# Second layer's attention: v on its own semaphore, first maxima at the end of their step, k's parts made earlier

## The diff under test

The load of v gets semaphores of its own (v_in), on which the weighted sum waits in its first step; the maxima, and the high parts on ACT, then wait for the twelve placing transfers only. On PE, DVE and in ORDER, the maxima of step 0 move from behind the first scores to the end of the step. For k, the sum moves from step 0 to step 3 of the unit before, the high part from step 2 to the end of step 0, the low part from step 3 to step 1, ahead of q's low part.

```diff
--- before.py
+++ after.py
@@ -1901,7 +1901,8 @@
         ps_o = psum(f"d{l}_ps_o")
 
         qk_in = [S(f"qk_in{g}") for g in range(GROUPS)]
-        LOADS = 1 + len(SLOTS_OF) * GH
+        v_in = [S(f"v_in{g}") for g in range(GROUPS)]
+        LOADS = len(SLOTS_OF) * GH
         m_in = [S(f"m_in{g}") for g in range(GROUPS)]
         out_out = S("out_out")
 
@@ -1966,7 +1967,7 @@
 
             return 1 if qb == 0 else 2 if qb == 1 else GH
 
-        ORDER = [((7, "q8"), (LEAD, 0), (5, "z"), (1, "turn")),
+        ORDER = [((7, "q8"), (5, "z"), (1, "turn"), (LEAD, 0)),
                  ((LEAD, 0), (5, "ka"), (LEAD, 1), (5, "kb"), (7, "k8")),
                  ((LEAD, 0), (LEAD, 1), (LEAD, 2), (LEAD, 3), (-1, "out")),
                  ((LEAD, 0), (LEAD, 1), (LEAD, 2), (LEAD, 3))]
@@ -2025,7 +2026,7 @@
                     u = GROUPS * b + g
                     wait(sp, pv, TPB * (u - GROUPS + 1))
                     sp.dma_start(v[:, g], v_view[bass.ds(b, 1), :, :, g * GH:(g + 1) * GH, :].rearrange(
-                        "o p t h c -> (o p) t (h c)")).then_inc(qk_in[g], 16)
+                        "o p t h c -> (o p) t (h c)")).then_inc(v_in[g], 16)
 
                 def place(b, offset):
 
@@ -2122,20 +2123,21 @@
                     nb, g, kb, n, u = at(b, offset)
                     _, fg, fu = unit_at(b, offset, 4)
                     side = (fg + 1) % 2
-                    if kb == 0 and inside(fu, UNITS):
-
-                        pool.wait_ge(drained, item(b, offset + 1 - TPB, "kb")[0] + 1)
-                        wait(pool, k_lo, fu)
-                        pool.tensor_tensor(k_sum[:, :], k_mixed[:, 0, :], k_mixed[:, 1, :], ALU.add
-                                           ).then_inc(summed, 1)
+                    ku = unit_at(b, offset, 5)[2]
+                    if kb == 1 and inside(fu, UNITS):
+                        pool.wait_ge(k_hi, fu + 1)
+                        pool.tensor_tensor(parts[:, side, K_LO], k_sum[:, :], parts[:, side, K_HI], ALU.subtract
+                                           ).then_inc(k_lo, 1)
                     if kb == 2 and inside(fu, UNITS):
                         pool.wait_ge(q_hi, fu + 1)
                         pool.tensor_tensor(parts[:, side, Q_LO], q_sum[:, :], parts[:, side, Q_HI], ALU.subtract
                                            ).then_inc(q_lo, 1)
-                    if kb == 3 and inside(fu, UNITS):
-                        pool.wait_ge(k_hi, fu + 1)
-                        pool.tensor_tensor(parts[:, side, K_LO], k_sum[:, :], parts[:, side, K_HI], ALU.subtract
-                                           ).then_inc(k_lo, 1)
+                    if kb == 3 and inside(ku, UNITS):
+
+                        pool.wait_ge(drained, item(b, offset - 2, "kb")[0] + 1)
+                        wait(pool, k_lo, ku)
+                        pool.tensor_tensor(k_sum[:, :], k_mixed[:, 0, :], k_mixed[:, 1, :], ALU.add
+                                           ).then_inc(summed, 1)
                     xb, xg, xu = unit_at(b, offset, 6)
                     if kb == 0 and xg == 0 and inside(xu, UNITS):
                         for i in range(2):
@@ -2197,11 +2199,6 @@
                         if inside(eu, UNITS):
                             act.wait_ge(qk_in[eg], 16 * LOADS * (eb + 1))
                         act.activation(parts[:, side, Q_HI], q_sum[:, :], ACT.Copy).then_inc(q_hi, 1)
-                    if kb == 2 and inside(fu, UNITS):
-                        act.wait_ge(summed, fu + 1)
-                        if inside(eu, UNITS):
-                            act.wait_ge(qk_in[eg], 16 * LOADS * (eb + 1))
-                        act.activation(parts[:, side, K_HI], k_sum[:, :], ACT.Copy).then_inc(k_hi, 1)
                     xb, xg, xu = unit_at(b, offset, 7)
                     if kb == 3 and xg == 0 and inside(xu, UNITS):
                         act.wait_ge(drained, item(b, offset - 2, "k8")[0] + 2)
@@ -2212,6 +2209,11 @@
                             act.activation(x_parts[:, X_HI[i], :], x_made[:, i, :], ACT.Copy).then_inc(x_hi, 1)
                     for i in range(scores - scores // 2, scores):
                         weigh(b, offset, i)
+                    if kb == 0 and inside(fu, UNITS):
+                        act.wait_ge(summed, fu + 1)
+                        if inside(eu, UNITS):
+                            act.wait_ge(qk_in[eg], 16 * LOADS * (eb + 1))
+                        act.activation(parts[:, side, K_HI], k_sum[:, :], ACT.Copy).then_inc(k_hi, 1)
                     if kb == LAG - 1 and inside(u - 1, UNITS):
 
                         act.wait_ge(pv, TPB * u)
@@ -2318,10 +2320,9 @@
                     kb = at(b, offset)[2]
                     if kb == 0:
                         leave_x(b, offset, 0, "q8")
-                    largest(b, offset, 0)
-                    if kb == 0:
                         mix_z(b, offset)
                         leave_m(b, offset)
+                    largest(b, offset, 0)
                     if kb == 1:
                         mix_k(b, offset, "ka")
                     largest(b, offset, 1)
@@ -2426,6 +2427,7 @@
                         return
                     pe.wait_ge(selected, n + 1)
                     if kb == 0:
+                        pe.wait_ge(v_in[g], 16 * (nb + 1))
                         wait(pe, o_copied, u)
                     for h in range(GH):
                         mm = pe.matmul(ps_o[32 * h:32 * h + VC, first(kb):SEQ], v[:, g, kb, h, :],
@@ -2459,7 +2461,8 @@
                     if kb == 0:
                         project_x(b, offset, "q8")
                     scores(b, offset, 0)
-                    for_maxima(b, offset, 0)
+                    if kb > 0:
+                        for_maxima(b, offset, 0)
                     if kb == 0:
                         scores(b, offset, 1)
                         project(b, offset, "z")
```

## What the kernel has to compute

```python
# per batch of 512 tokens, 16 heads of width 8, latent width L = 32
qkv = x @ c_attn_w.T + c_attn_b
q, k, v = heads of qkv
q_lat = q @ q2l_w.T + q2l_b;  k_lat = k @ kv2l_w.T + kv2l_b;  v_lat = v @ kv2l_w.T + kv2l_b
q_lat = q_lat * cos + rotate_half(q_lat) * sin
k_lat = k_lat * cos + rotate_half(k_lat) * sin
q_for_k = q_lat @ wqk_w.T + wqk_b
att = einsum('bhql,bhkl->bhqk', q_for_k, k_lat) * L ** (-0.5)
att = softmax(where(causal, att, -inf))
y_lat = einsum('bhqk,bhkl->bhql', att, v_lat)
y = (y_lat @ l2o_w.T + l2o_b) joined over heads, @ cproj_w.T + cproj_b
```

## Baseline

| what | value |
| --- | --- |
| time, median of 3 runs (lowest to highest) | 3103.1 us (3098.54 to 3104.48) |
| profiled execution: its own time, span | 3098.75 us, 3097.0 us |
| PE busy over the span | 2688.3 us (87%) |
| in the stretch 2000 to 2100 us, inside this attention: PE, DVE, ACT, POOL busy | 94.80, 76.36, 58.49, 68.63 us of 100 |
| in that stretch: granted TensorE clock, DMA share, GB/s | 1.00, 0.73, 173 |
| mask matmul of the maxima, L2382: first and last start | 1708.1 and 2573.9 us |
| one POOL subtraction for a low part (L2137), in the timeline | 1.28 us |
| placing of q's and k's parts at the start of the stage: first twelve issued from | 1695.93 us |

### One profiled run, no edit

How to read it: one execution, slowest core, us unless ns; L and a number is a source line. 1 busy time by engine, 2 the same in 40 slices (tenths; PEclk the granted TensorE clock), 3 DMA queues, 4 the chain that set the end, 5 groups by cost and what they waited for, 6 DMA issues and landing times. The chain is left out here.

```text
span 3097.0 us, 62437 instructions
## 1 busy us (share of the span) xinstructions
PE 2688.3 (87%) x15886; PEld 1832.4 (59%) x15886; DVE 1937.7 (63%) x4721; ACT 1427.8 (46%) x2253; POOL 1111.3 (36%) x1622
## 2 busy tenths in 40 slices
PE   3749999999999869999573899999999997999984
PEld 2525555455455469999561555555555555999974
DVE  2678888888888513322375777777777773333327
ACT  0316666666666612222361455556555554444431
POOL 1031111111111235540012566666676663554100
PEclk9769999999999979999755899999999998999996
DMA  6844444444444376662591777777777764777439
GB/s 221 256 95 72 69 72 68 74 71 73 70 67 74 57 263 211 211 205 68 148 310 46 176 170 174 174 173 175 174 173 175 173 165 124 227 231 223 129 94 281
DMA packets 518973, 465.60 MB, mean 150 GB/s; under 512 B 120336, under 2 KB 378224, under 8 KB 516592
## 3 DMA queue, kind: packets, MB, share of 16 engines
q1 hardware_dynamic: 473040, 396.42, 53.9%
q0 software_dynamic: 20000, 55.68, 5.1%
q10 hardware_dynamic: 25856, 12.59, 1.4%
HBM read 221.14 MB, written 115.41 MB: 109 GB/s over the span
## 5 line engine op out<-in xcount | busy, mean ns | idle before, releaser
L1539 DVE TENSOR_REDUCE d_maxima<-d_ps_m 128x1 f32<-128x512 f32 x1024 | 676.0, 687 | 106.5 <-PE d_ps_m L1612 96.1
L1504 ACT ACTIVATE d_probs<-d_ps_s 128x1024 f32<-128x1024 f32 x512 | 503.7, 1022 | 369.6 <-PE d_ps_s L1593 369.6
L2171 ACT ACTIVATE d_probs<-d_ps_s 128x512 f32<-128x512 f32 (+1 forms) x704 | 378.0, 561 | 260.3 <-PE d_ps_s L2360 259.9
L1612 PE MATMUL d_ps_m<-d_k,d_q 96*128 96x512 f32 x1024 | 397.8, 433 | 19.6 <-DVE d_ps_o L1520 19.1
L1018 PEld LDWEIGHTS c_ps_y<-c_down,c_hT 128*128 128x128 f32 x3328 | 404.8, 192 | 10.9
L1018 PE MATMUL c_ps_y<-c_down,c_hT 128*128 128x128 f32 x3328 | 405.4, 275 | 0.0
L1007 PE MATMUL c_ps_h<-c_xT,c_up 128*128 128x256 f32 x1664 | 400.6, 384 | 0.0
L2250 DVE CUSTOM_DVE_ANT_0 d_masked<-d_ps_m,mask 128x384 f32<-128x384 f32 (+1 forms) x512 | 302.7, 621 | 140.0 <-PE d_ps_m L2385 137.0
L1042 POOL DMA_INDIRECT routed<-c_y,c_tags x288 | 275.8, 957 | 288.8 <-DVE c_y L1117 215.8
L1472 POOL DMA_INDIRECT slots_in<-d_rows,d_index x128 | 124.0, 969 | 691.8 <-DMA d_rows<-xn 632.8
L1612 PEld LDWEIGHTS d_ps_m<-d_k,d_q 96*128 96x128 f32 x1024 | 196.1, 192 | 275.9 <-DVE d_maxima L1539 220.9
(11 more groups left out here) (291 smaller groups left out, 3456.2 us busy)
## 6 DMA issues: line engine op xcount, KB each, us to landing
d_qk<-d_parts SPq DMA_DIRECT2D x768, 128.0 KB
c_down<-in_down SPq DMA_DIRECT2D x152, 256.0 KB, 2.9
d_x<-d_x_parts SPq DMA_DIRECT2D x192, 128.0 KB, 2.4
c_up<-in_up SPq DMA_DIRECT2D x76, 258.0 KB, 2.8
c_up<-in_up SPq DMA_DIRECT2D x76, 256.0 KB, 2.7
c_rows<-slots_in SPq DMA_DIRECT2D x144, 132.0 KB, 2.7
d_q<-q SPq DMA_DIRECT2D x128, 128.0 KB
d_rows<-xn SPq DMA_DIRECT2D x256, 64.0 KB, 2.3
```

What stands on the lines that cost most here:

```text
L1504: act.activation(probs[:, offset % PROBS, 2 * pair:2 * pair + 2, 0:wide], pair_scores(kb, pair), ACT.Exp, scale=L.scale).then_inc(exps, 1)
L1539: dve.tensor_reduce(maxima[:, h, qb:qb + 1], ps_m[r][:, :], AX.X, ALU.max).then_inc(drained, 1)
L1612: mm = pe.matmul(bank[:, 0:wide], q[g][0:M_ROW, h, qb * P:(qb + 1) * P], k[g][0:M_ROW, h, 0:wide], start=True, stop=True)
L2171: act.activation(probs[kb][:, i * heads:(i + 1) * heads, :], ps_s[r][:, 0:heads * wide].rearrange("p (h n) -> p h n", h=heads), ACT.Exp, s ...
```

## Expected

The prediction took the issuing of SyncE's queue, 13.6 us a unit, as the bound. One 1.28 us subtraction at the start plus one or two microseconds of lead at the end made 2 to 3 us, so 3100.5 us, range 3086 to 3108.

## Timing with the edit

New time over old: 0.9979, so close to no change.

The changed kernel took 3094.97 us (median of 20 runs, 3089.62 to 3102.14) against 3102.03 us before: the ratio is 0.9979 with a 95% interval of 0.9971 to 0.9987, so 6.5 us faster (4 to 9). One execution of the kernel before, at 3490.51 us, ran in a slow state and does not enter the ratio. The forecast was 3100.5 us, with 2 to 3 us gained; the time lies in the range, the gain is 2.5 times as large as forecast.

What follows compares the result with a forecast made beforehand.

Steps and rivals of the forecast that it cites:

- That the removed wait would not pay: Mask matmuls ahead of the first maxima: TensorE's 33.7 us of waits for v turn up at other matmuls; units stay 13.6 us.
- Gain at the start, one subtraction of 1.28 us: Before the first placing: k's low part made ahead of q's saves about one 1.28 us subtraction, once.
- Gain at the end, one or two microseconds of lead: End of the stage: TensorE, freed of the wait for v, gets ahead once by one or two microseconds and keeps that.
- Delay handed back to the queue by a TensorE held at z, 19 us: Each unit: TensorE held at z passes 0.3 us to SyncE's queue, 64 x 0.3 = 19 us, 3122 us; slower given 0.09.
- Waits hidden in the queue's gaps, up to 38 us: SyncE's queue: half of 1.26 us of gaps over 60 units is hidden waiting, 38 us, 3070 us at best; faster given 0.24.

## Looking back

### Why the prediction was right about the queue and wrong about where the gain arises

**The main cause.** The change makes the kernel 6.5 us faster (ratio 0.9979, 0.9971 to 0.9987), and as far as the traces show, in the last units of the attention. Over 52 of the 64 units SyncE's queue of transfers sets the pace, and they take 715.85 us before and 716.27 us after. In the four units behind them the queue has time, and before the change it stood still 4.9 us in 3 waits until k's low part was made, ahead of placings (the twelve transfers of q's and k's parts of a unit). After the change it does not. These four units then take 51.81 instead of 56.28 us, and with the rest of the stage the end is 6.14 us shorter. Six kernels that make the same transfers from SyncE's queue, with all, parts or none of the change, bear it out: with 4.9, 2.9, 2.2, 1.7, 1.6 and 0 us of waits for a low part, the four units took 56.28, 54.42, 54.49, 53.53, 52.04 and 51.81 us in their traces.

The traces of the kernel before and of the changed one differ elsewhere too. The attention starts 3.70 us earlier in the second, though nothing was changed ahead of it, and its first seven units take 0.82 us more; the whole attention is 5.05 us shorter. One trace of each cannot give the 6.5 us of the medians.

**That the removed wait would not pay: right.** The prediction said that TensorE's 33.7 us of waits for v would turn up at another load, since the queue issues without a break. They turned into 35.8 us more of waits for x ahead of the projection z, with a unit's queue at 13.58 instead of 13.59 us. That the queue sets the pace, a run shows: with the two loads of token rows of each unit issued by ScalarE instead, and the same transfers, the kernel before took 3083.0 us and the changed one 3066.8 us, against 3100.0 us for the kernel before in the same session. What the change is worth rises from 6.5 to 16.2 us once the queue has time. That is still half of the 33.7 us, and only 5.21 us of it lie in the 52 units, from 699.98 to 694.77 us; TensorE is busy 671.74 us of the latter, so little of its idle time is left to gain.

Solid issues on one queue's track, while the transfers themselves are not the limit, are what the Trainium skill, Perfetto Trace Analysis, section "What 'DMA-bound' means", lists as a bound of its own: the issuing engine's sequencer track is solid, and its window is the making of descriptors, not the movement of data. This case's trace agrees in that issues fill 12.3 us of 13.6 us, at a DMA share of 0.73. The Trainium skill, DMA: Bandwidth & Descriptors, section "Issuing engines are not separate DMA queues", says that a second issuing engine only saves the sequencer's time, "which is usually small relative to the DMA itself". For one transfer that is roughly so here: a load of x takes 0.65 us to issue and lands 2.4 us after its issue (median). But twenty of them in one queue make up the pace, and moving two of the 20 issues to ScalarE gave 16 us (ratio 0.9949), and 33 us together with the change (0.9895).

**Gain at the start, one subtraction of 1.28 us: wrong.** The prediction took k's low part, made ahead of q's, to bring the first placing forward by one subtraction on POOL. The first placing starts 13.83 instead of 13.98 us after the first load of x. The queue's wait ahead of it, before and after:

```profile
SPq L71 <- POOL d_parts L2137: 8.0, 1, 8.0
```

```profile
SPq L71 <- POOL d_parts L2133: 7.8, 1, 7.8
```

Before it ended with k's low part (L2137), after with q's (L2133), 0.2 us shorter. POOL makes the two parts one right behind the other in both kernels, in 2.50 us (1693.37 to 1695.87 us before, 1689.49 to 1691.99 after), and the placing needs both; to change their order saves nothing. The term measured about 0.15 us.

**Gain at the end, one or two microseconds of lead: wrong in kind and too small, and this is the step that failed.** The prediction expected a lead that TensorE, rid of the wait for v, would keep to the end. It took "the queue hardly ever waits" from a window that stopped at 2500 us, let it hold to the end, and looked for a queue that is held up at the start alone. From the placing at 2500.87 us on the queue does wait: 4.9 us for k's low part. The change removes these waits, and the end got 6.14 us shorter instead of 1 to 2. K's parts moved up alone gave 3090.6 against 3100.0 us (ratio 0.9971, 0.9962 to 0.9981); moved up in the last three units alone, 3097.9 against 3100.9 us (0.9984, 0.9975 to 0.9993).

The time lies in the range because the range is wide, not because the sum held: its term at the start was too large by 1.1 us and its term at the end too small by 2.5 to 5, as the stretch behind the last placing is left out or counted.

**Why the halves do not add up.** V's semaphore and the maxima's place alone gave 0.998 (0.997 to 0.9989), k's parts alone 0.9971, both together 0.9979. A reading that fits is a ring: the placing waits for k's low part, v is issued behind the placing, the first maxima wait for v, and the step that makes the next low part comes behind the maxima. Either half cuts it: with k's parts untouched and v off the maxima's semaphore, the queue's wait for k's low part at the end fell from 4.9 to 1.6 us all the same. The ring was not run by itself, and whether the second half costs something after the first (the intervals overlap) is open. Open is also where the rest of the halves' gain arises: by the medians it is 9 and 6 us, while their traces, taken of executions 8.7 and 6.0 us over these medians, show 2.7 and 3.3 us less waiting at the end.

**The two dangers named.** Delay handed back to the queue by a TensorE held at z, 19 us, did not come: the 52 units differ by 0.4 us. Waits hidden in the queue's gaps, up to 38 us, were not there to be removed either: the five gaps of a unit hold 1.26 us before and after.

**What stays open.** Of the 6.14 us at the end, 1.67 lie behind the last placing, where the granted clock was 0.92 before and 0.98 after. In the six traces this last stretch goes with the clock: 46.31 us at 0.98, 47.02 at 0.96, 47.98 and 48.08 at 0.92, 48.63 at 0.91, 52.37 at 0.82. So the 1.67 us may be the clock's rather than the change's; no run separates them. Without them the traces show 4.47 us, at a clock of 0.97 before and 1.00 after. And with the rows on ScalarE, the runs do not separate the queue's saved time from the other queue and the earlier issue that the rows then have.

### What to carry to other kernels

Before a wait is priced, ask what the engine it ends on is itself bound by: here a queue that issues 20 transfers of about 0.6 us a unit was the slowest engine, though busy times did not show it, and a reordering of who waits for it moved the wait and not the time. Read the start and the end of a pipelined stage as stretches of their own, since the engine that sets the pace in the middle may wait there. If a queue is full, try first to give issues to an engine with time to spare; here the reordering was worth 6.5 us before that and 16.2 us after it.

### What the runs showed of the hardware

The granted TensorE clock at the end of this stage differs between traces of kernels that do the same work. In the stretch behind the last placing it was 0.92 in the kernel before, where TensorE is busy 36 of 48 us; 0.98 after the change; and 0.82 with v's semaphore and the maxima's place alone, where the stretch took 52.37 us. A mean between 0.50 and 1.00 says that a part of the stretch ran at 1.2 and the rest at 2.4 GHz. In the kernel before the clock was 1.00 from 2540 to 2570 us and 0.83 in the 10 us behind them, after 10 us in which TensorE was busy 7.76 us. In the 52 units ahead of the end, where TensorE is busy 94 to 97% of the time, it was 0.99 or 1.00 in every trace. A difference of 5 us between these kernels is therefore to be read from medians, and from single traces only in which stretch it may lie.
